# A scan whose decay matrices come from running sums spread by DMA, with a down product of full rows

**Profiler page.** How to read it: one execution, slowest core, us unless ns; L and a number is a source line. 1 busy time by engine, 2 the same in 40 slices (tenths; PEclk the granted TensorE clock), 3 DMA queues, 4 the chain that set the end, 5 groups by cost and what they waited for, 6 DMA issues and landing times. The chain is left out here.

```text
span 1118.0 us, 20249 instructions
## 1 busy us (share of the span) xinstructions
PE 963.8 (86%) x5908; PEld 833.6 (75%) x5908; DVE 748.1 (67%) x2207; ACT 593.5 (53%) x1341; POOL 561.0 (50%) x491
## 2 busy tenths in 40 slices
PE   5278999999999999999999998858999999999500
PEld 4256788788887788887777776657999999999500
DVE  4458678778688677788678755567655555555365
ACT  4355545646546455466365433447666666666323
POOL 0022322635535435545355456646777777777622
PEclk9589899999999899999899989879999999999855
DMA  5000180211111210111111334836787877877595
GB/s 187 22 28 5 56 285 12 77 50 34 49 35 36 74 53 35 49 34 45 42 34 55 111 112 152 266 87 100 128 130 124 132 128 126 132 126 129 63 394 206
DMA packets 84432, 110.25 MB, mean 99 GB/s; under 512 B 12073, under 2 KB 70377, under 8 KB 84201
## 3 DMA queue, kind: packets, MB, share of 16 engines
q0 software_dynamic: 26832, 36.13, 19.8%
q1 hardware_dynamic: 56345, 68.65, 19.4%
q10 hardware_dynamic: 1152, 4.19, 0.9%
HBM read 53.08 MB, written 55.59 MB: 97 GB/s over the span
## 5 line engine op out<-in xcount | busy, mean ns | idle before, releaser
L1488 POOL DMA_INDIRECT sums<-yo,y_row x143 | 225.3, 1575 | 96.9 <-ACT yo L1584 62.0
L1501 PE MATMUL bank<-we,xT 128*128 x858 | 158.3, 334 | 4.8 <-DVE we L1454 4.2
L667 POOL DMA_INDIRECT x_rows<-x,sloti x128 | 140.9, 1101 | 36.5 <-issue 29.3
L1501 PEld LDWEIGHTS bank<-we,xT 128*128 128x128 f32 x858 | 138.6, 191 | 6.3 <-issue 6.2
L708 PE MATMUL bank<-x1T,sup 128*128 128x256 f32 x704 | 124.8, 300 | 3.4 <-DVE hf L1213 3.3
L698 POOL TENSOR_TENSOR rstd<-vare,half 128x1 f32<-128x1 f32 x32 | 17.9, 559 | 190.8 <-DVE vare L1334 190.8
L949 ACT ACTIVATE gs<-bank 128x256 f32<-128x256 f32 x80 | 30.7, 383 | 156.0 <-PE bank L710 155.6
L1501 PE MATMUL bank<-we,hTe 88*128 x858 | 112.5, 280 | 0.7 <-ACT hTe L1570 0.7
L708 PEld LDWEIGHTS bank<-x1T,sup 128*128 128x128 f32 x704 | 101.8, 195 | 10.8 <-DVE hf L1213 5.2
L1501 PEld LDWEIGHTS bank<-we,hTe 88*128 88x128 f32 x858 | 109.0, 189 | 1.0 <-issue 1.0
L1610 DVE TENSOR_TENSOR xT<-bank,xT 128x256 fp32r<-128x256 f32 x143 | 54.3, 420 | 79.1 <-ACT xT L1564 79.1
(11 more groups left out here) (216 smaller groups left out, 2158.5 us busy)
## 6 DMA issues: line engine op xcount, KB each, us to landing
xr<-x_rows SPq DMA_DIRECT2D x143, 132.5 KB, 3.0
ys<-sums SPq DMA_DIRECT2D x24, 512.0 KB, 10.4
sums<-padrow SPq DMA_DIRECT2D x2, 4096.0 KB
raw_e<-in_up SPq DMA_DIRECT2D x16, 352.0 KB
uTb<-in_uT SPq DMA_DIRECT2D x8, 512.0 KB, 4.1
ut<-in_u SPq DMA_DIRECT2D x32, 128.0 KB, 2.0
sums<-acc SPq DMA_DIRECT2D x32, 128.0 KB, 1.7
out_dram<-res_c ACTq DMA_DIRECT2D x8, 512.0 KB, 3.5
```

Source lines behind the costliest of these rows:

```text
L667: pool.indirect_dma_start(kept.x_rows, bass.IndirectOffsetOnAxis(ap=sloti[:, m % SLOTS, j:j + 1].bitcast(U32), axis=0), x1[:, m % SLOTS], ...
L1488: pool.indirect_dma_start(kept.sums[t % TABLES], bass.IndirectOffsetOnAxis(ap=y_row[:, r:r + 1].bitcast(U32), axis=0), yo[:, t % YO], None ...
L1501: return pe.matmul(out, x[:, a, j * P:(j + 1) * P], we[0:rows].rearrange("p a e n -> p (a e n)")[:, bass.ds(at_col + ((1 - b) * NE * W + j ...
```

**Old kernel.**

- time, median of three: 1110.37 us
- profiled execution: 1120.09 us, span 1118.0 us, granted TensorE clock 0.924
- busy in the span: PE 963.8 us (86%), DVE 748.1 (67%), ACT 593.5 (53%), POOL 561.0 (50%)
- 0 to 60 us: PE 26.35, DVE 28.60, ACT 25.49; clock 0.75
- 60 to 150 us: PE 77.68, DVE 60.30, ACT 46.98; clock 0.87, then 0.93
- 150 to 580 us: PE 419.87, DVE 332.10, ACT 235.71, POOL 200.90; clock 0.97; DMA share 0.16
- 580 to 640 us: PE 56.82, DVE 46.35, ACT 33.95; clock 1.00
- 640 to 1075 us: PE 383.12, DVE 252.10, ACT 234.80, POOL 286.03; clock 0.94; DMA share 0.70

**Computes.**

```python
dt_s = jax.nn.softplus(dt + dt_bias)
dA = jnp.exp(dt_s * A)                       # one decay for each token and head
def step(state, inp):
    dA_t, dt_t, B_t, C_t, x_t = inp
    dB = dt_t[:, :, None] * B_t[:, None, :]
    state = dA_t[:, :, None, None] * state + x_t[..., None] * dB[:, :, None, :]
    return (state, jnp.einsum('bn,bhpn->bhp', C_t, state))
...
x = _layernorm(x + mamba(x))
shared = (silu_and_mul(x @ shared_gate_up_w.T) @ shared_down_w.T) * sigmoid(x @ sgate_w.T)
routing_weights = softmax(x @ gate_w.T)
topk_w, topk_ids = lax.top_k(routing_weights, 4)
out = shared + sum over the experts e of coef_e * (silu_and_mul(x @ w13_e.T) @ w2_e.T)
x = _layernorm(x + out)
```

**Modification.** The running sums of a sequence (8 heads x 128 tokens for each chunk) are copied from PSUM, stored to memory by eight DMAs, and one DMA a chunk brings them back spread over all 128 partitions, straight into one of three buffers of E. ScalarE then takes exp(cum[t] - cum[s]) in place, with -cum[s] as a bias for each partition: eight activations of 128 columns instead of two of 512, one chunk ahead, in the middle of a step behind the Square; it loads Silu's table right behind them instead of Exp's at the end of the step. The difference matmuls, the rows, their rounding and the masks for them leave. The down product's sixth matmul takes 128 rows, the last 64 of them zeros on both sides. At the end of the scan the ranks of the last 512 tokens are asked for ahead of a down product instead of behind it.

```diff
-            def lay_rows(b, h):
+            def store_cum(b):
 
                 sp.wait_ge(cs_ready, b + 1)
-                until(sp, rows_ready, 2 * b + h)
-                for q in range(QB):
-                    for a in range(2):
-                        r = QR * q + 2 * NH + a
-                        sp.dma_start(rows_raw[r:r + 1], csg[QR * q + a * NH:QR * q + (a + 1) * NH, b % 2, h].bitcast(F32)).then_inc(rows_in, 16)
+                for c in range(CH):
+                    r = QR * (c % QB)
+                    sp.dma_start(cums[b, c].rearrange("(h t) -> h t", h=NH), cum[r:r + NH, b % 2, c // QB]).then_inc(cum_out, 16)
+
+            def spread_cum(n):
+
+                b, c = n // CH, n % CH
+                until(sp, y_made, n - EB + 1)
+                sp.wait_ge(cum_out, 16 * CH * (b + 1))
+                sp.dma_start(E[:, n % EB].rearrange("p h t -> p (h t)"),
+                             cums[b, c:c + 1].to_broadcast([P, NH * P])).then_inc(cum_in[n % EB], 16)
...
+            store_cum(0)
+            spread_cum(0)
+            spread_cum(1)
...
-                if 0 < b < BATCH and c == 0:
-                    lay_rows(b, 1)
                 if b + 1 < BATCH and c == CH - 2:
-                    lay_rows(b + 1, 0)
+                    store_cum(b + 1)
+                if n + 2 < NC:
+                    spread_cum(n + 2)
...
-                    n = P if f < FULL else REST
-                    mm = pe.matmul(PO[:, at(i, DM)], hf[0:n, p % 2, f, at(i)], sdn[0:n, f], start=f == 0, stop=f == FG - 1)
+                    mm = pe.matmul(PO[:, at(i, DM)], hf[:, p % 2, f, at(i)], sdn[:, f], start=f == 0, stop=f == FG - 1)
...
-                pe.wait_ge(rows_ready, 2 * b + k + 1)
-                until(pe, y1_ready, carried(n - 1) if n else 0)
-                until(pe, E_ready, 2 * n)
-                until(pe, state_ready, n)
-                at_row = slice(QR * q, QR * q + QR)
-                for j in range(2):
-                    pe.matmul(PD[j][:], csg[at_row, b % 2, k], rows[at_row, k, 4 * j:4 * j + 4],
-                              start=True, stop=True).then_inc(diff_made, 1)
...
-            go_down(NC - 4)
             slice_up(PAIRS - 1, 0)
             rank(BLOCKS - 1)
+            go_down(NC - 4)
...
-            def round_rows(b, h):
-
-                act.wait_ge(rows_in, (2 * b + h + 1) * 2 * QB * 16)
-                until(act, diff_made, 2 * (b - 1) * CH + 2 * QB * (h + 1))
-                act.copy(rows[:, h], rows_raw[:]).then_inc(rows_ready, 1)
+            def decay(n):
+
+                b, c = n // CH, n % CH
+                act.wait_ge(cum_in[n % EB], (n // EB + 1) * 16)
+                act.wait_ge(cs_ready, b + 1)
+                for h in range(NH):
+                    e = act.activation(E[:, n % EB, h], E[:, n % EB, h], ACT.Exp, bias=ncum[:, b % 2, c * NH + h:c * NH + h + 1])
+                    if h % 4 == 3:
+                        e.then_inc(E_ready, 1)
...
-            act.activation(warm[:], ones[:, 0:1], ACT.Exp)
+            decay(0)
...
-                until(act, y_made, n)
-                for j in range(2):
-                    act.wait_ge(diff_made, 2 * n + j + 1)
-                    act.activation(E[:, 4 * j:4 * j + 4].rearrange("p h t -> p (h t)"), PD[j][:],
-                                   ACT.Exp).then_inc(E_ready, 1)
...
                 act.activation(zs[:], yg[:], ACT.Square, accum_out=ss[:]).then_inc(ss_ready, 1)
+                if n + 1 < NC:
+                    decay(n + 1)
+                if b + 1 < BATCH and c == 3:
+                    dt_exponent(b + 1)
+                act.activation(warm[:], ones[:, 0:1], ACT.Silu)
...
-                if n + 1 < NC:
-
-                    act.activation(warm[:], ones[:, 0:1], ACT.Exp)
...
-                until(dve, diff_made, 2 * (b - 1) * CH)
-                sums = bank_of(key)[:, ROWS:ROWS + 2 * P]
-                own.done(dve.tensor_scalar(cst[:].rearrange("p g t -> p (g t)"), sums, lone[:], None, ALU.add))
-                dve.scalar_tensor_tensor(csg[:, b % 2].rearrange("p g t -> p (g t)"), cst[:].rearrange("p g t -> p (g t)"),
-                                         coef[:], sums, ALU.mult, ALU.add).then_inc(cs_ready, 1)
...
+                own.done(dve.tensor_scalar(ncum[:, b % 2], bank_of(key)[:, 0:CH * NH], -1.0, None, ALU.mult))
+                dve.tensor_copy(cum[:, b % 2].rearrange("p g t -> p (g t)"), bank_of(key)[:, ROWS:ROWS + 2 * P]).then_inc(cs_ready, 1)
...
+            dve.memset(hf[REST:P, :, FULL], 0.0).then_inc(consts, 1)
+            dve.memset(sdn[REST:P, FULL], 0.0).then_inc(consts, 1)
```

More of the change, by code:

```diff
@@ L299, in mamba @@
     DL = NE + TOPK + 1
+    EB = 3
     with ExitStack() as ctx:
@@ L311, in mamba @@
         wout = sb("wout", [P, KI, DM])
-        rows_raw = sb("rows_raw", [P, NH, P])
-        rows = sb("rows", [P, 2, NH, P], F32R)
-        E = sb("E", [P, NH, P])
+        E = sb("E", [P, EB, NH, P])
+        cum = sb("cum", [P, 2, 2, P])
+        ncum = sb("ncum", [P, 2, CH * NH])
         xtok = sb("xtok", [P, DI])
@@ L331, in mamba @@
         dts = sb("dts", [P, 2, CH * NH])
-        csg = sb("csg", [P, 2, 2, P], F32R)
-        cst = sb("cst", [P, 2, P], F32R)
         res = sb("res", [P, DM])
@@ L348, in mamba @@
         before = sb("before", [P, P])
[L349 to L352, removed]
         ss = sb("ss", [P, 1])
@@ L380, in mamba @@
         hf = sb("hf", [P, 2, FG, PAIR])
+        cums = nc.dram_tensor("cums", (BATCH, CH, NH * P), F32, kind="Internal").ap()
         win_in = sem("win_in")
@@ L387, in mamba @@
         consts = sem("consts")
-        rows_set = sem("rows_set")
         aexp_ready = sem("aexp_ready")
@@ L397, in mamba @@
         u_in = [sem("u_in0"), sem("u_in1")]
-        rows_in = sem("rows_in")
-        rows_ready = sem("rows_ready")
+        cum_out = sem("cum_out")
+        cum_in = [sem(f"cum_in{j}") for j in range(EB)]
         pa_made = sem("pa_made")
@@ L418, in mamba @@
         xdt_ready = sem("xdt_ready")
-        diff_made = sem("diff_made")
         E_ready = sem("E_ready")
@@ L462, in mamba @@
         sup_raw = xc[:, 1].rearrange("p g n -> p (g n)")[:, 0:KD * 2 * F].rearrange("p (k n) -> p k n", k=KD)
-        CONSTS = 10
+        CONSTS = 12
         POOL_BASE = 5
@@ L583, in store_sum @@
                 sp.dma_start(kept.sums[0][m * P:(m + 1) * P, :], acc[:, m % 2]).then_inc(acc_out[m % 2], 16)
-            sp.wait_ge(rows_set, 1)
-            lay_rows(0, 0)
-            lay_rows(0, 1)
+            store_cum(0)
+            spread_cum(0)
+            spread_cum(1)
             sp.wait_ge(consts, CONSTS)
@@ L852, in tensor @@
                 product(PX[:], lambda a, d: us[:, k, a, d, at(q)], lambda a, d: win[:, a, d, 0:DI]).then_inc(z_made, 1)
+                until(pe, y1_ready, carried(n - 1) if n else 0)
+                until(pe, state_ready, n)
                 if c:
-                    pe.wait_ge(E_ready, 2 * n + 1)
                     pe.matmul(PD[0][:], xc[:, k, GC, at(q)], state[:], start=True, stop=True).then_inc(inter_made, 1)
@@ L860, in tensor @@
                         pe.wait_ge(M_ready, 2 * n + 1 + h // 4)
-                    mm = pe.matmul(PY[:, at(h, HD)], E[:, h], xdt[:, at(h, HD)], start=True, stop=True)
+                    mm = pe.matmul(PY[:, at(h, HD)], E[:, n % EB, h], xdt[:, at(h, HD)], start=True, stop=True)
                 mm.then_inc(y_made, 1)
@@ L864, in tensor @@
                 pe.wait_ge(btok_ready, n + 1)
-                pe.wait_ge(E_ready, 2 * n + 2)
                 pe.matmul(PD[1][:], btok[:], xs[:], start=True, stop=True).then_inc(st_made, 1)
@@ L977, in scalar @@
                 conv_silu(0, g)
-            round_rows(0, 0)
             u_hi(1)
-            round_rows(0, 1)
-            act.activation(warm[:], ones[:, 0:1], ACT.Exp)
+            decay(0)
             for n in range(NC):
@@ L996, in scalar @@
                 act.copy(btok[:], PG[:, P:2 * P]).then_inc(btok_ready, 1)
[L997 to L1000, removed]
                 if b + 1 < BATCH and c == 6:
@@ L1046, in scalar @@
                     slice_silu(*up)
-                if n + 1 < NC:
-                    act.activation(warm[:], ones[:, 0:1], ACT.Exp)
-                if b + 1 < BATCH and c == 3:
-                    dt_exponent(b + 1)
                 for piece in raws_of(last):
@@ L1118, in softplus_end @@
                 own.done(dve.scalar_tensor_tensor(dts[:, b % 2], pl, 2.0, m0, ALU.mult, ALU.add))
[L1119 to L1122, removed]
+                dve.tensor_tensor(dA[:, :, 0:NH], dts[:, b % 2].rearrange("p (c h) -> p c h", c=CH),
+                                  bc(ah[:], 1, [P, CH, NH]), ALU.mult).then_inc(dA_ready, 1)
             def split_sums(b):
@@ L1128, in split_sums @@
                 dve.wait_ge(dec_ready, b + 1)
-                until(dve, diff_made, 2 * (b - 1) * CH)
-                sums = bank_of(key)[:, ROWS:ROWS + 2 * P]
```

(13 more changed lines are left out.)

**Forecast.** The prediction took TensorE's matmul stream to bound the scan, as long as no other engine's chain gets in its way. Its terms: 1110.4 - 38.5 + 6 - 1, near 1077 us, 8 times in 10 between 1067 and 1092 us.

**Effect.** The edit cost 1.2% of the run time.

The changed kernel takes 1126.41 us (median of four runs, 1122.85 to 1130.21) where the kernel before takes 1110.57 us: a ratio of 1.0122, 95% interval 1.0084 to 1.0160. It is slower, and the prediction of 1077 us was wrong. The profiled execution took 1130.21 us, the longest of the four; that of the kernel before took 1120.09 us, some 10 us above its median.

The account below looks back on a forecast made before the run.

Parts of the forecast that it names:

- The stream: TensorE's matmuls in the scan: difference matmuls (0.66 us a step, about 21 us) and down-product gaps (17.5 us) leave, together 38.5 us.
- The second term: Down product on TensorE: full rows in place of the 64-row pair return about 0.55 us each, 17.5 us in 32 products.
- The step that failed: ScalarE: two table loads (1.28 us each) and eight exponentials (0.2 us each), about 4.2 us, fit a 4.93 us wait.
- took back 4 us for the block: In some steps, as ScalarE's gap shrinks, a gate's Silu comes later and a bank is free later: 4 us lost.
- Two us were set down as a loss: At the start, the sums go to memory and back before step 0: 2 us lost.
- The ranks: At the scan's end, the ranks asked for earlier return about 1 us.
- The way to the other side: In 32 steps, ScalarE's block and spread transfers delay late slices, losing 1.4 us each: about 1117 us; slower had 0.04.

**Why the prediction was wrong.**

- **The stream.** The prediction took the two matmuls a step that make the differences of the sums (0.66 us) and the gaps around the down product's 64-row matmul (0.55 us a product) out of TensorE's stream, 38.5 us in all. That held roughly: over 31 of the 32 steps the matmul stream, counted at full speed, fell from 566.4 to 529.5 us, a count that is good to some 10 us. The second term was too large: with full rows in the down product alone a step without waits went from 20.08 to 19.70 us, 0.38 us a product, and the stream fell by 9.2 us instead of 17.5. (The kernel went from 1114.9 to 1098.96 us, for the clock cost less as well.) That the whole comes near 38.5 us is in part luck.

- **The step that failed: "about 4.2 us, which just fits the 4.93 us in which ScalarE waits there".** The change puts two table loads and the eight exponentials for the next chunk into one block on ScalarE, in the middle of a step behind the Square, and the prediction held that they fit an idle stretch there. It was wrong three times. The eight exponentials took 2.45 us instead of 1.6, for half the columns did not mean half the time: 0.39 us each for 128 columns, 0.31 from start to start. With both loads the block is 5.2 us. The room was read in one step, and in that step it is smaller once TensorE's stream is shorter: about 4.5 us, from the end of the Square's sum at 345.73 to the end of the product for the gate's Silu at 350.20. And not every step has that room: in every fourth step, the last one before new 512 tokens, the convolution's last Silu stands right behind, and the next step's first transposes need it; there ScalarE had waited for only 3.50 us in the kernel before (step 15). TensorE's wait for that Silu rose from 1.0 to 12.3 us in seven such steps; three of them, steps 7, 15 and 23, took 21.3 us instead of 17.0.

- **The main cause.** ScalarE's block of two table loads and eight exponentials, in front of the step's late Silus, keeps TensorE waiting, and its clock falls more often. With the block cut to 2.7 us (Silu, whose table is loaded already, in place of the eight exponentials, all else as changed) the kernel took 1089.93 us, 0.9798 of the kernel before, where the change gives 1.0122. With the exponentials moved back to the start of their own step it took 1087.76 us, 0.9803 of before. The prediction took back 4 us for the block; without its two loads a step the kernel is some 36 us faster. Over 31 steps TensorE's idle time had grown by 26.5 us, and the low clock cost 28.2 us more than before. The block is not all: 1090 us is still 13 us above the forecast, and with the short block TensorE stays idle for 40.7 us instead of 28.9, above all for btok (ScalarE's copy of B, 10.0 us) and for the decay matrices (10.5 us, 2.7 before). What makes these waits was not tried by itself.

- **The second half of the bill is the clock.** At the start of step 14 the changed kernel's TensorE waited for 2.07 us for a hidden slice, and then ran at half its clock, 1.2 instead of 2.4 GHz (granted clock 0.50 from 334 to 336 us). In the kernel with the short block the same wait is 0.92 us, and the clock stays at 1.00. The same four matmuls take 2.07 us in the one and 1.19 us in the other:

```profile
333.64 2.07 PE L709 MATMUL bank<-us,win 128*128 128x512 f32 x4 [2.07 <-DVE hf L1197]
```

```profile
317.35 1.19 PE L709 MATMUL bank<-us,win 128*128 128x512 f32 x4 [0.92 <-DVE hf L1197]
```

In step 15, behind waits of 1.05 and 0.34 us, it fell again (0.84 over the step; 1.00 with the short block). A long wait does not always bring the fall: in the changed kernel without ten other pairs of table loads (the next point) the wait in step 14 was 2.07 us too, and the clock stayed at 1.00. Nor are all falls the block's: in step 24 the changed kernel (waits of 2.08, 0.98 and 0.99 us) and that with the short block (0.87, 1.01 and 1.00 us) both show 0.79. The prediction had no term for the clock, though the kernel before shows such a fall in a few steps (0.86 in step 24, behind a wait of 1.70 us).

- **Loads at other places.** The prediction counted two loads a step, as before. But while Exp's table stayed in at the step's start, the router's Exp and the chunk decays used it without a load of their own; now each brings Exp's table and then Silu's again, ten pairs of 2.57 us. With these ten away alone the kernel took 1109.0 us, 0.9972 of the kernel before, where the change gives 1126.4 us and 1.0122: nearly half of what the short block gave. The two do not add up, for with the short block the ten pairs cost nothing that can be measured (1089.93 us with them, 1091.15 without). TensorE's waits did not change with the ten away (54.7 us idle instead of 55.4); in the profile it shows in the clock's part alone (29.3 us instead of 54.1, between the longest execution of the one, 1130.21 us, and one of the shortest of the other, 1106.78). Why the clock fell less there is open; that kernel also computes other values in the places of these Exps, and whether values matter to the clock was not tried.

- **The start and the end.** Two us were set down as a loss for the sums' way through memory ahead of step 0; it was a gain of 7.8 us: two turns of eight small transfers with a rounding each left that path, and ScalarE's wait for the sums ended at 45.75 instead of 53.45 us. This is read from the traces and was not tried by itself. The ranks, asked for earlier at the scan's end, were to return 1 us; the part behind the last step is as long as it was (440.9 and 441.0 us), and over all the runs it lies between 438.2 and 442.3, so 1 us can't be told.

- **The way to the other side was the right one.** The prediction named it, the block and the spread transfers that hold up the late slices so that ScalarE's order sets the step, at about 1117 us, and gave a slower kernel 4 in 100. Of the two it is the block: with the transfers kept and the exponentials moved the kernel took 1087.76 us. And the loss is not the 1.4 us in every step that it reckoned with, but waits of up to 2.5 us in some steps and the clock behind them.

**What to carry to other kernels.**

Before work is moved into an engine's idle gap, look at the gap in every kind of step, after the saving that shrinks it, and at which engine needs the result that stands right behind it. A table load moved from one place to another is not free even if their count in the plan stays the same: list every activation between the two places that used the table that was in. And when TensorE is the bound, a wait of one or two us can cost twice, once as itself and once as a stretch at half clock, as the one of 2.07 us did here.

**What the hardware showed that was not expected.**

VectorE's normalization of x1 took 0.41 us in 27 of 32 steps of the kernel before and about 1.13 us in 23 of 32 of the changed one, where it fell together with GpSimd's multiplication for xs. xs is the weighted input that GpSimd makes for the state. VectorE in the kernel before, then VectorE and GpSimd in the changed one:

```profile
336.45 0.42 DVE L1340 TENSOR_SCALAR x<-res,mv,rstd 128x256 f32<-128x256 f32 x1 [0.60 <-POOL rstd L698]
```

```profile
331.97 1.16 DVE L1318 TENSOR_SCALAR x<-res,mv,rstd 128x256 f32<-128x256 f32 x1 [0.60 <-POOL rstd L699]
```

```profile
331.94 1.04 POOL L679 TENSOR_TENSOR xs<-xtok,din 128x512 f32<-128x512 f32 x1
```

xs runs from 331.94 to 332.98 us, and the normalization, issued 0.03 us after it, ends 0.15 us behind it, as if it had stood still. The page "SBUF — State Buffer" of the Trainium skill ("Who interferes with whom") says that a VectorE instruction in a two-port mode and a GpSimd instruction exclude each other for the whole instruction; the trace agrees with the exclusion (1.16 us instead of 0.42), and no run shows whether this instruction is in such a mode. Ordering xs behind the normalization brought it back to 0.41 us, and stretched VectorE's product for E, beside which xs then ran, from a median of 0.68 to 1.53 us.

Small activations are dear: 128 columns with a bias for each partition took 0.387 us each (median), 512 columns without one 0.601 us. The page "ScalarE: Activation LUTs" of the Trainium skill ("What ACT_TABLE_LOAD costs") gives about 280 ns + 0.833 ns a column for such an activation, from which 387 ns can be estimated; the trace agrees.

The clock does not follow the waits alone. In the changed kernel and in the one with the ten other pairs of loads away TensorE's waits are alike, and the clock cost 54.1 and 29.3 us; the ten runs of the latter lie between 1106.2 and 1123.22 us, with mean clocks from 0.922 down to 0.908. And step 11 of the kernel before shows 0.85 with no idle time in it at all (22.37 us long, TensorE busy for 22.37): the clock fell there to 0.50 in the course of 32 matmuls of 8 columns each (L728, 5.55 us from 273.54), which count as busy.
